# Closing steps of each layer: hidden blocks 4 and 5 in the scores' banks, transposes ahead of the second product, weight loads in other steps, normalise ahead of the maximum

### What does this kernel compute?

```python
def block(h, p):                       # four layers; 12 heads of 16, hidden width 768
    h = h + axial_attn(layer_norm(h), wq_t, wk_t, wv_t, wo_t, bot, 'time')    # 32 x 32 scores
    h = h + axial_attn(layer_norm(h), wq_s, wk_s, wv_s, wo_s, bos, 'space')   # 64 x 64 scores
    x = layer_norm(h)
    return h + gelu(x @ w1 + bb1) @ w2 + bb2
out = x + four_blocks(group_norm(x))
```

### What was edited?

- In closing steps the hidden blocks 4 and 5 are written to the scores' banks and not to X0 and X1. They wait there until VectorE has subtracted the maximum of `now`, and the next scores wait for the GELU.
- In closing steps the v product of the new group is taken soon after q and k; ScalarE copies it before the GELU. In the second closing step (`alone`) the space output projection comes after the q and k products.
- The transposes of the MLP row and of the next layer's row now stand before the second product (`mlp_down`) in closing steps.
- The first-layer loads of the output projections and the MLP leave the opening. In every layer they are issued at time groups 5, 6 and 7, in place of 0, 2 and 3; the next layer's time q, k, v weights (in the last layer the input again) at space group 2 in place of 0.
- In steps with `proj` and no MLP row, VectorE normalises that row before it takes the maximum of the scores.

```diff
-        soon = not self.mlp and not (self.new_s and self.new.c >= 2)
+        soon = not (self.mlp and self.now_s) and not (self.new_s and self.new.c >= 2)
+        self.alone = self.closing and not self.old_s
...
-                if s.now_s and s.now.c == 0:
+                if s.now_s and s.now.c == 2:
...
-                if s.now_t and not s.now.first and s.now.c in (0, 2, 3):
+                if s.now_t and s.now.c in (5, 6, 7):
+                    sp.wait_ge(x_cp["t"], l * GROUPS + GROUPS)
+                    if s.now.c == 5:
+                        for kind in "ts":
+                            load_wo(kind, l)
+                    elif s.now.c == 6:
                         load_up(l)
                     else:
                         load_down(l)
...
-            for kind in "ts":
-                load_wo(kind, 0)
-            load_up(0)
-            load_down(0)
...
             def scores_time(g):
                 scores_ready(g)
+                if g.c in (1, 2) and not g.first:
+                    pe.wait_ge(gelu_done, g.l * GROUPS - 2 + g.c)
...
+            def hidden(m, t, closing):
+                return (bank(Y0 + t, m * P, (m + 1) * P) if m < 4 else
+                        bank((S0 if closing else X0) + t, (m - 2) * P, (m - 1) * P))
...
-                    if m == 4:
+                    if m == 4 and closing:
+                        pe.wait_ge(sub_done, now.tile(1) + 1 if now else LAYERS * LAYER_ATT * GT)
+                    elif m == 4:
...
-                if s.mlp:
+                if s.mlp and not s.alone:
                     out_projection_space(s.mlp)
...
                     qk_tail(s.new)
...
+                if s.alone:
+                    out_projection_space(s.mlp)
...
+                if s.mlp:
+                    turn_mlp(s.mlp)
+                if s.mlp and s.end:
+                    turn_end(s.end, s.new, s.closing)
                 if s.closing:
...
                     mlp_down(s.down, s.old2_t)
-                if s.mlp:
-                    turn_mlp(s.mlp)
-                if s.mlp and s.end:
-                    turn_end(s.end, s.new)
...
                 if s.proj and not s.mlp:
                     residual("t", s.proj)
                     stats("s", s.proj)
+                    normalise("s", s.proj)
                 if s.now:
                     max_sub(s.now, 0, 2 if s.now_t else 1)
...
-                if s.proj:
+                if s.proj and s.mlp:
                     normalise("s", s.proj)
```

More of the change, by code:

```diff
@@ L330, in load_qkv, with set_apart @@
             load_split(queue, v, l, wv[kind], wv_tail[kind], 0, 0, D, done)
+        def set_apart(queue, g, seqs):
+            queue.wait_ge(ptc_done, g.N + 1)
+            apart(queue)
+            if g.has(1):
+                queue.wait_ge(av_mm, g.tile(0))
+            else:
+                queue.wait_ge(s_const, 2)
+            apart(queue)
+            for s in seqs:
+                rows = slice(s * T, (s + 1) * T)
+                queue.dma_start(ptt[rows, s, :], pr[g.u][1][rows, :]).then_inc(s_ptt, 16)
         def opening_bank(c):
@@ L372, in load_down, with load_weights @@
                 sp.dma_start(b2[:, :], w["b2"][bass.ds(l, 1), :].to_broadcast([P, D])).then_inc(s_wm, 16)
-            def load_next_layer(s):
-                if s.now_s and s.now.c == 0:
+            def load_weights(s):
+                if s.now_s and s.now.c == 2:
                     l = s.now.l
@@ L388, in load_next_layer @@
                     load_qkv(sp, "s", l, s_wb)
-                if s.now_t and not s.now.first and s.now.c in (0, 2, 3):
+                if s.now_t and s.now.c in (5, 6, 7):
                     l = s.now.l
[L391 to L400, removed]
+                    sp.wait_ge(x_cp["t"], l * GROUPS + GROUPS)
+                    apart(sp)
+                    if s.now.c == 5:
+                        for kind in "ts":
+                            load_wo(kind, l)
+                    elif s.now.c == 6:
                         load_up(l)
                     else:
[L403 to L406, removed]
                         load_down(l)
@@ L439, in stage_space @@
                   .then_inc(s_ostage[g.u], 16)
[L441 to L452, removed]
             def step(s):
@@ L459, in step @@
                 if s.old_t:
-                    set_apart(s.old)
-                load_next_layer(s)
+                    set_apart(sp, s.old, range(TSEQ))
+                load_weights(s)
             stage_time(Group(0, "t", 0, 0))
@@ L514, in turn_opening_loop, with turn_end @@
                 turn("t", g, dst)
-            def turn_end(g, new):
+            def turn_end(g, new, closing):
                 pe.wait_ge(xnd["t"], ln_count("t", g) + 1)
-                pe.wait_ge(qk_cp, new.att + 1)
+                pe.wait_ge(v_cp if closing else qk_cp, new.att + 1)
                 turn("t", g, X0)
@@ L547, in qk_main @@
                     pe.wait_ge(v_cp, g.att)
+                if g.kind == "t" and g.c in (2, 3) and not g.first:
+                    pe.wait_ge(x_cp["t"], g.l * GROUPS + GROUPS - 5 + g.c)
                 for m in range(3):
@@ L679, in out_projection_space, with mlp_main @@
                 out_projection("s", g, os_[g.u], Y0)
-            def hidden(m, t):
-                return bank(Y0 + t, m * P, (m + 1) * P) if m < 4 else bank(X0 + t, (m - 2) * P, (m - 1) * P)
-            def mlp_main(g, proj, prev_proj, new, end):
+            def hidden(m, t, closing):
+                return (bank(Y0 + t, m * P, (m + 1) * P) if m < 4 else
+                        bank((S0 if closing else X0) + t, (m - 2) * P, (m - 1) * P))
+            def mlp_main(g, proj, prev_proj, now, new, end, closing):
                 pe.wait_ge(x_cp["2"], g.N + 1)
@@ L699, in mlp_main, with mlp_tail @@
                     for t in range(GT):
-                        pe.matmul(hidden(m, t), w1[:, m * P:(m + 1) * P], x3[:, t * P:(t + 1) * P],
+                        pe.matmul(hidden(m, t, closing), w1[:, m * P:(m + 1) * P], x3[:, t * P:(t + 1) * P],
                                   start=m in (0, 4), stop=False, skip_group_check=True)
-            def mlp_tail(g, blocks):
+            def mlp_tail(g, blocks, closing):
                 for m in blocks:
                     for t in range(GT):
-                        mm = pe.matmul(hidden(m, t), w1_tail[tail(t), m * P:(m + 1) * P], x3[tail(t), GTOK:GTOK + P],
-                                       start=False, stop=True, skip_group_check=True)
+                        mm = pe.matmul(hidden(m, t, closing), w1_tail[tail(t), m * P:(m + 1) * P], x3[tail(t), GTOK:GTOK + P], start=False, stop=True, skip_group_check=True)
                 mm.then_inc(w1_mm, 1)
@@ L754, in step @@
                     out_projection_time(s.proj)
+                for g in s.opening[:1]:
+                    turn_opening(g, Y1)
+                if s.mlp:
+                    turn_mlp(s.mlp)
+                if s.mlp and s.end:
+                    turn_end(s.end, s.new, s.closing)
                 if s.closing:
@@ L759, in step @@
                     mlp_down(s.down, s.old2_t)
-                for g in s.opening[:1]:
-                    turn_opening(g, Y1)
-                if s.mlp:
-                    turn_mlp(s.mlp)
-                if s.mlp and s.end:
-                    turn_end(s.end, s.new)
                 if s.old_s and not s.closing:
@@ L770, in step @@
                 if s.mlp:
-                    mlp_main(s.mlp, s.proj, s.prev_proj, s.new, s.end)
+                    mlp_main(s.mlp, s.proj, s.prev_proj, s.now, s.new, s.end, s.closing)
                 if s.v_late:
@@ L774, in step @@
                 if s.mlp:
-                    mlp_tail(s.mlp, range(4))
+                    mlp_tail(s.mlp, range(4), s.closing)
                 if s.v_late:
@@ L778, in step @@
                 if s.mlp:
-                    mlp_tail(s.mlp, range(4, MT))
+                    mlp_tail(s.mlp, range(4, MT), s.closing)
                 if s.old_s and not s.closing:
@@ L1119, in out_copy_space, with gelu @@
                 act.copy(os_[g.u][0:CH, :, t * P:(t + 1) * P], o).then_inc(o_cp, 1)
-            def gelu(g):
+            def gelu(g, closing):
                 for m in range(MT):
@@ L1127, in gelu @@
                     apart(act)
-                    src = two_banks(Y0, m * P, (m + 1) * P) if m < 4 else two_banks(X0, (m - 2) * P, (m - 1) * P)
+                    src = two_banks(Y0, m * P, (m + 1) * P) if m < 4 else \
+                        two_banks(S0 if closing else X0, (m - 2) * P, (m - 1) * P)
                     ins = act.activation(gt[g.u][:, m, :].rearrange("p (t n) -> p t n", t=GT), src,
@@ L1143, in step @@
                     weights_copy(s.old, 0)
+                if s.new and s.closing and s.old_s:
+                    out_copy_space(s.old, 0)
                 if s.new and (s.new.apart or s.v_soon):
                     v_copy(s.new)
-                if s.old_s:
```

(10 more changed lines are left out.)

### What did one profiled run look like?

One profiled execution on the slowest core, in us unless ns is written; L12 is line 12 of the kernel. 1 busy time (PEld: TensorE's weight loads), 2 busy tenths in 40 slices (PEclk: granted clock), 3 DMA queues, 4 the chain that ended last, 5 costly groups with the idle time before them and its releaser, 6 DMA issues.

```text
span 2005.8 us, 57925 instructions
## 1 busy us (share of the span) xinstructions
PE 1806.5 (90%) x22080; PEld 1577.5 (79%) x22080; DVE 1235.2 (62%) x2536; ACT 1263.9 (63%) x3140; POOL 723.4 (36%) x1373
## 2 busy tenths in 40 slices
PE   5688899999878889999978889999987888999997
PEld 3577688988767679898967767998887776888886
DVE  4656667776435666777634566777653566676752
ACT  2455577777545567787744556878764555777772
POOL 4566223232236532323225633233222662232320
PEclk9799999999889999999989999999998999999999
DMA  5133100000023300000103320000001323000100
GB/s 119 32 85 81 45 9 13 10 6 19 14 71 88 79 24 9 14 9 2 28 17 95 93 53 13 10 10 10 6 24 41 101 74 94 9 14 9 41 13 17
DMA packets 82802, 75.46 MB, mean 38 GB/s; under 512 B 21072, under 2 KB 73304, under 8 KB 82520
## 3 DMA queue, kind: packets, MB, share of 16 engines
q1 hardware_dynamic: 82520, 71.65, 13.5%
HBM read 18.13 MB, written 3.15 MB: 11 GB/s over the span
## 4 chain that ended last, share of the span: by engine, by line
PE 71%; DVE 7%; ACT 7%; issue 5%; POOL 4%; DMA 4%; SPq 3%; ACTq 0%; DVEq 0%; POOLq 0%
PE ps L718 13%; PE ps L700 9%; PE ps L662 8%; PE ps L600 6%; PE ps L550 6%; PE ps L706 5%; PE ps L621 4%; PE ps L556 4%; PE ps L635 3%; PE ps L654 3%; SPq L452 3%; PE ps L569 3%; PE ps L497 2%; DMA ptt<-p 2%; POOL kbd L1248 2%
## 5 line engine op out<-in xcount | busy, mean ns | idle before, releaser
L1248 POOL TENSOR_SCALAR kbd<-k,mask 128x256 f32<-128x256 f32 (+1 forms) x1024 | 413.2, 425 | 286.5 <-ACT q L1071 286.4
L718 PE MATMUL ps<-w,gt 128*128 128x192 f32 x1536 | 273.7, 336 | 6.8 <-ACT ot_all L1111 4.7
L718 PEld LDWEIGHTS ps<-w,gt 128*128 128x128 f32 x1536 | 255.0, 194 | 13.6 <-ACT ot_all L1111 5.5
L892 DVE TENSOR_TENSOR h<-h,ps 128x384 f32<-128x384 f32 x192 | 105.7, 551 | 256.9 <-PE ps L718 177.1
L927 DVE TENSOR_REDUCE sm<-p 128x12 f32<-128x768 f32 (+1 forms) x192 | 182.4, 950 | 129.3 <-ACT p L1095 129.1
L908 DVE TENSOR_REDUCE mx<-ps 128x12 f32<-128x768 f32 (+1 forms) x192 | 181.8, 947 | 118.1 <-PE ps L600 117.6
L1095 ACT ACTIVATE p<-p 128x768 f32<-128x768 f32 x192 | 156.4, 839 | 113.0 <-DVE p L919 112.1
L1239 POOL TENSOR_TENSOR rstd_t<-ve_t,mhalf 128x2 f32<-128x2 f32 x64 | 44.9, 702 | 505.0 <-DVE ve_t L863 505.0
L700 PEld LDWEIGHTS ps<-x,w 128*128 128x128 f32 x1536 | 180.9, 196 | 38.4 <-ACT x L1055 34.6
L700 PE MATMUL ps<-x,w 128*128 128x128 f32 x1536 | 193.3, 284 | 13.3 <-ACT x L1055 13.3
L600 PE MATMUL ps<-kbd,q 64*32 64x128 f32 (+1 forms) x4608 | 201.4, 316 | 4.1 <-DVE p L919 3.5
(11 more groups left out here) (98 smaller groups left out, 3545.9 us busy)
## 6 DMA issues: line engine op xcount, KB each, us to landing
ptt<-p SPq DMA_DIRECT2D x256, 96.0 KB
ostage<-ot_all SPq DMA_DIRECT2D x64, 192.0 KB, 2.6
stage<-xt_all SPq DMA_DIRECT2D x64, 128.0 KB, 2.0
stage<-xt_all SPq DMA_DIRECT2D x128, 32.0 KB, 1.9
h<-in_x SPq DMA_DIRECT2D x8, 384.0 KB, 6.1
xt_all<-in_x SPq DMA_DIRECT2D x1, 3072.0 KB, 12.5
out<-h SPq DMA_DIRECT2D x16, 192.0 KB, 2.0
w<-in_L_conv_W SPq DMA_DIRECT2D x4, 576.0 KB
```

Source lines behind the costliest of these rows:

```text
L718: mm = pe.matmul(bank(O0, t * D, (t + 1) * D), gt[g.u][:, m, t * P:(t + 1) * P], w2[:, m, :], start=(m == 0), stop=(m == MT - 1))
L1248: ins = pool.tensor_scalar(kb[:, j, :], k[:, :], mask[:, j:j + 1], 0.0, ALU.mult, ALU.add)
```

### How fast was the old version?

| | |
|---|---|
| time, median of 3 (lowest to highest) | 2008.95 us (2007.02 to 2010.78) |
| profiled execution, its time and its span | 2007.53 us, 2005.8 us |
| PE busy (matmul), PEld (weight load) | 1806.5 us (90%), 1577.5 us (79%) |
| DVE, ACT, POOL busy | 62%, 63%, 36% |
| chain that ended last, by engine | PE 71%, DVE 7%, ACT 7%, issue 5%, POOL 4%, DMA 4%, SPq 3% |
| stage<-xt_all transfers, median from issue to landing | 2.0 us (128 KB), 1.9 us (32 KB) |

### What did the forecast say?

TensorE, busy for 90% of the span, was taken to bound the long middle of each layer. Terms of -33 - 3 - 12 + 12 + 8 = -28 us gave 1981 us, with a range of 1955 to 2000 us.

### Faster or slower?

Change in run time: +1.8%.

The changed kernel takes 2045.09 us (median of 4, 2043.73 to 2049.61), the kernel before in the same session 2009.87 us (median of 4, 2007.02 to 2013.01). The ratio is 1.0179, with a 95% interval of 1.0156 to 1.0201: slower by 1.8%, where faster was forecast. The profiled execution has a span of 2047.9 us, against 2005.8 us before.

What follows compares the result with a forecast made beforehand.

Steps and rivals of the forecast that it cites:

- The middle of each layer: Long middle of each layer, where TensorE bounds: the change was to do nearly nothing.
- The joints, where one layer ends and the next begins: Between layers: 8 us of TensorE's waits filled, 3 us from fewer gaps; 11 us a joint, 33 us gained.
- The cost of the loads in their new place: Time steps 5 to 7: loads hold up two steps by perhaps 3 us in all, four layers, 12 us lost.
- The gain from the loads' leaving the joint: At the joints: staged activations no longer queue behind the weights; 4 us a joint, 12 us gained.
- Normalisation first: VectorE waits for GpSimd's inverse deviation, delaying maximum and exponential: five steps a layer at 0.4 us, 8 us lost.
- The end of the last layer: At the end of the last layer: about 3 us more gained.
- My strongest way to slower: Loads hold three time steps by 7.5 us in four layers, 90 us less 48 gained: about 2050 us; slower 0.07.

### Why was the prediction wrong?

The forecast was 1981 us, 28 us less than before; measured were 35 us more. The main cause is the move of the weight loads to time groups 5, 6 and 7: the staged activations queued behind them land about 11 us after their issue, in steps of 6 to 7 us. With the loads alone put back in their old steps the kernel took 1997.88 us, beside 2004.25 us of the kernel before, where the full change is 1.8% slower than it: some 43 us by the two ratios. Each term in turn; t7 is time group 7, s4 space group 4, and a step is measured from GpSimd's start on one group's keys to its start on the next:

- **The middle of each layer: right.** It was to stay as it was, and from s4 to s15 the profiles before and after agree to 0.1 us in each layer.
- **The joints, where one layer ends and the next begins: right.** The new order was to fill 8 us of TensorE's idle time a joint and give back 3 us by the clock, 33 us at three joints. From t1 to t5 the three joints got 35.1 us shorter. TensorE's waits there fell from 20.8, 20.2 and 20.1 us to 12.0, 12.4 and 10.0 us, 26.7 us in all; the other 8.4 us lie in the time in which it worked. At the first joint the wait of 3.6 us for v became 0.5 us, the GELU's 3.1 us became 1.0 and 1.2 us, and the 3.4 us for the turned MLP row gave way to 2.7 us for the same row's normalisation, so that part gave little. The second product, which took 5.96 us with the granted clock at 0.54, took 4.4 us or less. With only this part of the change kept, the kernel took 1980.19 us beside 2004.25 us: a gain of 27 us by the ratio, with the loss at the end in it.
- **The cost of the loads in their new place: the step that failed.** The prediction said that they would hold up two steps by 3 us in all per layer, 12 us. The steps t7 to t9 took 102.9 us where they had taken 53.3 us: 49.6 us in four layers, 12.4 us a layer. The landing behind the weights was in front of me, 9.52 us at the joint, and it was 10.87, 10.56, 10.72 and 11.48 us in the new place, little more. What I did not do is set it against the room that a transfer has. SyncE issues the staged activations of group 9 right behind the 768 KB of the up weights. At the joints the step in which it was issued lasts 13.7 us, and TensorE stood 2.4 to 3.0 us there. At t6 to t9 a step lasted 6.1 to 7.2 us, and little of it is hidden: TensorE stood 9.7, 9.8, 8.4 and 9.2 us in one wait in the four layers. In the first it did no matmul at all from 140 to 145 us, and from 145 to 150 us the granted clock was 0.50.
- **The gain from the loads' leaving the joint: not there.** I took 4 us a joint. From t1 to t5 the joints took 196.4 and 193.7 us in the two profiles with the loads away, and 191.9, 200.4 and 192.3 us in the three with the new order and the loads back; the last two differ by 8 us with the same code there, so a small cost is not excluded, but 12 us are not there. In the kernel before, the transfer landed at 591.79 us, and TensorE, which stood 3.0 us, started its product only at 593.12 us. With the loads gone it stood 2.6 us before the same product; for what, the profile does not show. A piece of the chain is not a saving.
- **Normalisation first: right in its way, its size off.** The term was 8 us. With VectorE's maximum put back ahead of the normalisation the kernel took 17 to 18 us less in timed runs, with the loads in either place; the steps t14 to s4 of the profiles got 28 to 30 us shorter, which is more than the timed runs bear out. I had taken 0.4 us for the wait for GpSimd's inverse deviation in each of five steps a layer. It had been 0.6 us on average in 11 steps, with the maximum and the subtraction running beside GpSimd's work; with nothing ahead of it, it was 1.6 us in 20 steps, 31.7 us against 6.8 us in all. VectorE's maximum, the exponential and ScalarE's copies for the next projection stand behind that wait, and the steps that begin with t15, s0 and s1 took 1.6, 1.7 and 2.2 us longer in the second layer.
- **The end of the last layer: the wrong sign.** I took 3 us gained. It lost 6.6 us. Where a next layer follows, its products fill most of the time of the LayerNorm (2.7 us of waiting are left at a joint). In the last layer the second product was the only filler, and the new order has the transposes, which need the LayerNorm, ahead of it. With that order, and the order of ScalarE's copies with it, undone for the last layer alone, on top of the loads and the normalisation put back, the stretch went from 79.4 to 72.6 us.

My strongest way to slower, the loads holding up three time steps by the full landing, for 2050 us, named the right mechanism, and slower stood at 7%, because I had given the loads' cost by a guess and not by a comparison of two durations on the page. That its figure is close to the measured time is in part luck. It counted three steps of 7.5 us; in the trace one long landing in each layer does most of the harm, and the next one, 6.1 to 7.0 us behind the down weights, cost no step of its own (the step that begins with t9 took 6.1 us in every layer). And it took off 12 us for the loads' leaving the joints and 3 us for the end, which were not gained, and left out the normalisation.

The Trainium skill, in "DMA: Bandwidth & Descriptors", section "Queues, rings and completion order", says that SyncE's queue has one ring on each of the 16 DMA engines, and that each DMA engine consumes the descriptors of a ring in ring order. This trace is in keeping with it: the staged activations that follow the up weights on SyncE's queue landed 10.87 us after their issue, against a median of 2.1 us.

What stays open: whether the same bytes in smaller pieces, two or more steps apart, would fit into t5 to t12. It wasn't tried. The loads of time groups 5 to 7 were not put back apart from the loads of space group 2, though the steps t7 to t9 alone hold 49.6 us of the loss. Nor is the joints' gain split between the scores' banks, the early v product and the place of the transposes.

### What carries over to other kernels?

Before a transfer is moved, set the landing time of what stands behind it on the queue against the length of the steps around the new place; the quiet-looking stretch with short steps has the least room. When an engine's order is turned, ask which work used to cover the wait, price the wait without it, and list what is queued behind it. And a new order that pays where a next layer fills the gaps has to be looked at apart in the last layer, where nothing does.

### What did the runs show of the hardware that was not expected?

- The DMA engines were not all busy while the long landing ran. It was issued at 137.04 us and landed at 147.91 us. The mean busy share of the 16 engines was 0.47 and 0.51 in the two 5 us stretches around the issue of the up weights, and reached 0.81 only from 140 to 145 us, while TensorE already stood still. A mean does not show whether one engine was full, and why the landing takes so long stays open:

```profile
130.00:135.00 5.00, 3.16 (x38) 2.67 (x31) 2.18 (x4) 1.37 (x3) 3.76 (x7) 1.00 0.47 120
135.00:140.00 5.00, 3.40 (x106) 2.71 (x104) 3.01 (x4) 3.61 (x13) 2.49 (x6) 1.00 0.51 156
140.00:145.00 5.00, 0.00 (x0) 0.00 (x0) 1.94 (x3) 0.13 (x1) 2.24 (x4) 0.67 0.81 206
145.00:150.00 5.00, 1.86 (x8) 1.86 (x9) 0.00 (x0) 0.00 (x0) 0.00 (x0) 0.50 0.39 91
```

  (Stretch, length, busy PE, PEld, DVE, ACT, POOL with the number of instructions, granted clock, DMA share, GB/s.)

- A wait can cost more than itself. In the last closing steps of the changed kernel TensorE waited 1.70 us and 3.91 us ahead of two of the second products and 2.03 us for the GELU ahead of the third. The granted clock was 0.54 from 2005 to 2010 us, 0.57 from 2025 to 2030 us and 0.74 from 2040 to 2047 us, and the three products took 6.69, 5.29 and 5.86 us. The kernel before has 4.10, 5.58 and 4.18 us for them.
